# Negated maxima of a group of heads: three or six transfers in place of twelve

## What was changed

The nine query buffers become slices of one tensor, so that the rows of consecutive heads lie side by side in one partition. A store then takes one of the three parts for all heads of the group up to the end of the ring: 64 rows of 128 values in place of 16. Where the group runs over the end of the ring (six of the 16 groups) there is a second run of stores from buffer 0. The waits count the stores so issued.

```diff
+def neg_stores(g):
+
+    return sum(PARTS if HG * m % HR <= HR - HG else 2 * PARTS for m in range(g + 1))
...
-        qh = [sb(f"qh{r}", [STACK + PARTS, S], BF16) for r in range(HR)]
+        qs = sb("qs", [STACK + PARTS, HR, S], BF16)
+        qh = [qs[:, r, :] for r in range(HR)]
...
                 def put_neg(g):
                     sp.wait_ge(neg_done, 4 * (g + 1))
-                    for h in range(HG):
+                    first = HG * g % HR
+                    run = min(HG, HR - first)
+                    for h0, r0, heads in ((0, first, run), (run, 0, HG - run))[0:1 if run == HG else 2]:
                         for n in range(PARTS):
-                            sp.dma_start(qh[(HG * g + h) % HR][STACK + n:STACK + n + 1, :].rearrange(
-                                "a (t c) -> a t c", c=P), neg[g % 2][h * QT:(h + 1) * QT, n, :]).then_inc(neg_in, 16)
+                            sp.dma_start(qs[STACK + n:STACK + n + 1, r0:r0 + heads, :].rearrange("a h (t c) -> a (h t) c", c=P),
+                                         neg[g % 2][h0 * QT:(h0 + heads) * QT, n, :]).then_inc(neg_in, 16)
...
-                        dve.wait_ge(neg_in, 16 * HG * PARTS * (g - 1))
+                        dve.wait_ge(neg_in, 16 * neg_stores(g - 2))
...
-                        pe.wait_ge(neg_in, 16 * HG * PARTS * (g + 1))
+                        pe.wait_ge(neg_in, 16 * neg_stores(g))
```

## The program it belongs to

```python
qkv = jnp.einsum('bsm,qhdm->qbhsd', x, W_qkv)
Q, K, V = (qkv[0], qkv[1], qkv[2])
scores = jnp.einsum('bhqd,bhkd->bhqk', Q, K)
scores = jnp.where(causal_mask, NEG_INF, scores) * scale
attn = jax.nn.softmax(scores, axis=-1)
ctx = jnp.einsum('bhqk,bhkd->bhqd', attn, V)
```

## Where the time went without the edit

| | us |
|---|---|
| time, median of 3 (lowest to highest) | 3037.58 (3026.82 to 3042.08) |
| the profiled execution's own time | 3040.84 |
| its span in the trace | 3038.9 |
| TensorE matmul busy | 2626.2 (86%) |
| VectorE busy | 2210.4 (73%) |
| ScalarE busy | 1737.7 (57%) |
| second-pass matmuls (L1252): busy, idle before | 866.9, 125.7 |
| first-pass matmuls (L1178): busy, idle before | 922.1, 104.6 |

### One profiled run, no edit

One profiled execution on the slowest core, in us unless ns is written; L12 is line 12 of the kernel. 1 busy time (PEld: TensorE's weight loads), 2 busy tenths in 40 slices (PEclk: granted clock), 3 DMA queues, 4 the chain that ended last, 5 costly groups with the idle time before them and its releaser, 6 DMA issues. The chain is left out here.

```text
span 3038.9 us, 49478 instructions
## 1 busy us (share of the span) xinstructions
PE 2626.2 (86%) x16192; PEld 1315.9 (43%) x16192; DVE 2210.4 (73%) x5295; ACT 1737.7 (57%) x3557; POOL 643.8 (21%) x665
## 2 busy tenths in 40 slices
PE   6877899999889898988989898988988649999991
PEld 5761333333323332323333332332332349999990
DVE  6988888778687787868778686878751367767762
ACT  3650367667556565656656565655657327767760
POOL 2224333000010101011010101011010144655663
PEclk8995799999999999989999898999989759999995
DMA  4879778201313124030312313041210634555557
GB/s 149 284 274 280 282 284 300 71 25 51 92 35 79 50 65 110 8 110 23 95 47 68 84 34 101 20 106 41 63 48 15 189 122 80 90 89 88 88 80 238
DMA packets 219136, 331.30 MB, mean 109 GB/s; under 512 B 28752, under 2 KB 159312, under 8 KB 218896
## 3 DMA queue, kind: packets, MB, share of 16 engines
q1 hardware_dynamic: 139744, 170.69, 19.0%
q0 software_dynamic: 58032, 136.67, 17.5%
q10 hardware_dynamic: 21120, 20.97, 2.1%
HBM read 140.23 MB, written 187.20 MB: 108 GB/s over the span
## 5 line engine op out<-in xcount | busy, mean ns | idle before, releaser
L972 ACT ACTIVATE probs<-ps 128x512 f32<-128x512 f32 (+3 forms) x2560 | 1201.2, 539 | 883.2 <-PE ps L1256 419.7
L996 DVE TENSOR_REDUCE early<-ps 128x1 f32<-128x512 f32 x1536 | 1007.2, 685 | 258.3 <-PE ps L1178 221.4
L1178 PE MATMUL ps<-kh,qh 96*128 96x512 bf16 (+3 forms) x2560 | 922.1, 376 | 104.6 <-DVE early L996 43.1
L1252 PE MATMUL ps<-qh,kh 99*128 99x512 bf16 (+3 forms) x2560 | 866.9, 364 | 125.7 <-DMA qh<-neg 65.8
L1268 PE MATMUL ps<-probs,vs 128*32 128x512 f32 (+3 forms) x5120 | 627.9, 564 | 0.0
L1178 PEld LDWEIGHTS ps<-kh,qh 96*128 96x128 bf16 x2560 | 255.7, 101 | 765.1 <-DVE early L996 322.2
L992 DVE CUSTOM_DVE_ANT_0 junk<-ps,causal 128x128 bf16<-128x128 f32 (+3 forms) x1024 | 480.9, 484 | 70.6 <-PE ps L1178 64.9
L1252 PEld LDWEIGHTS ps<-qh,kh 99*128 99x128 bf16 x2560 | 253.1, 100 | 415.4 <-ACT probs L972 229.0
L908 POOL DMA_INDIRECT rows_out<-row,place_a x96 | 95.2, 992 | 1277.0 <-DVE place_a L695 1251.4
L1667 POOL DMA_INDIRECT acc<-y,to x156 | 250.3, 1605 | 119.2 <-ACT y L1722 73.4
L1256 PE MATMUL ps<-ident_b,causal_b 128*128 128x128 bf16 x1024 | 221.0, 227 | 0.0
(11 more groups left out here) (227 smaller groups left out, 2908.7 us busy)
## 6 DMA issues: line engine op xcount, KB each, us to landing
rows_out<-row POOLq DMA_DIRECT2D x129, 544.0 KB, 3.5
xg<-rows_out SPq DMA_DIRECT2D x39, 544.0 KB
v_ones<-vt SPq DMA_DIRECT2D x16, 1024.0 KB, 6.4
vs<-v_ones SPq DMA_DIRECT2D x16, 1024.0 KB, 6.7
contexts<-ctx_out SPq DMA_DIRECT2D x64, 256.0 KB
q_parts<-parts SPq DMA_DIRECT2D x32, 384.0 KB, 3.8
k_parts<-parts SPq DMA_DIRECT2D x32, 384.0 KB, 4.6
qh<-q_parts SPq DMA_DIRECT2D x64, 192.0 KB, 3.4
```

The source lines that it names most:

```text
L972: nc.scalar.activation(probs[u % PB][:, h, q0:TB], bank(s % SB)[:, q0:TB], ACT.Exp, scale=SCALE).then_inc(exp_done, 1)
L996: nc.vector.tensor_reduce(early[:, h, t, k0 // CW:k0 // CW + 1], tile, AX.X, ALU.max).then_inc(max_done, 1)
L1178: nc.tensor.matmul(tile[:, 0:w], qh[a % HR][0:STACK, t * P:(t + 1) * P], kh[a % HR][0:STACK, k0:k0 + w], start=True, stop=True).then_inc(m ...
L1252: mm = nc.tensor.matmul(bank(s % SB)[:, q0:TB], kh[a % HR][:, kt * P:(kt + 1) * P], qh[a % HR][:, j * TB + q0:(j + 1) * TB], start=True, s ...
```

## Expected

The prediction took the kernel to be bound by a transfer at the start of each four-head group, SyncE's twelve serial stores. From 3037.6 us it took 60 for the wait and 20 for the clock: 2958 us, range 2932 to 2990.

## Timing with the edit

The edit saved 2.8% of the run time.

The changed kernel took 2947.14 us in the median of 8 runs (2942.08 to 2952.75), the kernel before beside it 3030.32 us (3024.13 to 3043.21). The ratio is 0.9719, with a 95% interval of 0.9699 to 0.9739: 2.8% faster, about 83 us by the medians.

A forecast was written before the change was run, and what follows sets the result against it.

The forecast's parts named there:

- The wait: Start of each four-head group: fewer serial SyncE stores take off some 60 of 65.8 us of TensorE idle time.
- a small rest where the ring wraps: In the six wrapping groups, six issues take about 4.1 us; data there at 1324.4, before or just as TensorE arrives.
- The clock: Behind each boundary's idle time: 2.8 us of work lost to lower clock; at most 45 us back, 20 counted.
- the next limit: Behind the gap VectorE, busy 3.28 of 4 us, becomes the limit, so the clock term counts 20 us, not 45.
- the loads behind the stores: Loads for later groups, behind the stores on the queue, start earlier and are off the path; no size given.
- The sum: Whole kernel: 3037.6 less 60 for the wait and 20 for the clock gives 2958 us.
- The other side: Group-start stores of 64 rows into one partition issue and land four times as slowly: about 3060 us; slower given 0.02.

## Afterwards

### Why the prediction was right

The main cause: TensorE waited at the start of each of the 16 groups of heads for the last of twelve stores that SyncE issues one after the other at 0.59 us each. With three or six issues that wait fell from 65.8 to 4.0 us in all, and behind it the matmuls no longer run at half the clock, but in the first group. It is shown by the run that left the large stores and put stores of 16 rows ahead of them until there were twelve issues again: the wait came back to 70.9 us and the time to 1.0022 of that before (1.0008 to 1.0036).

- **The wait.** I took off about 60 of the 65.8 us, by an issue of 0.59 us and a landing of 1.7 us, and expected a small rest where the ring wraps. Measured: 61.8 us gone. Right, though of the 4.0 us that are left only 0.7 stand where the ring wraps; 3.28 us are in the first group, which I had not set apart. With six issues in every group the kernel took the same time (ratio to before 0.9698, against 0.9719 for the change) and 6.9 us of waiting, so six issues are already just short enough.
- **The clock.** I read that TensorE, after standing idle for 3.68 us, ran at 0.50 and then 0.79 of full clock for 8 us, allowed 45 us at most over all groups, but counted 20, since I expected VectorE to be the next limit. This term was too small. TensorE's busy time in the attention fell by 36.3 us for the same matmuls, and with the wait filled by unused matmuls, which kept the clock at 1.00, the old kernel took 0.9898 of its time (0.9876 to 0.9920), about 31 us less, though nothing useful started earlier. VectorE was not the limit: it was busy 3.28 and 3.42 of 4 us behind the new boundary, and TensorE all of the time.
- **What was given back.** I called the loads behind the stores off the path. But the last store of the softmax sums stands behind them on the same queue, VectorE needs those sums three times in the kernel, and TensorE then waits for VectorE. VectorE's three waits grew from 18.2 to 26.8 us and TensorE's behind them by the same 8.6 us. The two groups where they grew most (by 3.9 and 3.6 us) became only 1.2 and 2.3 us shorter, where an ordinary one became 6.4 us shorter. This is the step that failed, by 8.6 us. That the queue's order holds the sums back was read from the traces and not tried.
- **The sum.** In the traces' stretch of attention, which holds 15 of the 16 waits, 58.0 us from the wait and 36.3 from the clock, less 8.6 on the sums and with some 4 us less of other waits, make 89.5 us. By the medians the gain is 83 us; I had said 80. The clock was counted too low and the loss on the sums not at all, and the two errors pulled against each other, so that the sum came so close is in part luck. Of the 11 us between the predicted 2958 us and the measured 2947, 7 are the kernel before, whose median was 3037.6 us in the runs I had and 3030.3 beside the change.
- **The other side.** I named as the strongest danger that a store of 64 rows is issued and lands four times as slowly as one of 16. It is issued in 590 ns in place of 589; the median landing rose from 1.7 to 2.2 us, and the slack at most boundaries took that. The time of 3060 us that I gave it was also mis-worked: the six stores of a wrapping group hold the same 192 rows as twelve stores of before, so by a cost for each row they would have taken no longer. The layout alone, with the twelve stores kept, gave 0.9998 (0.9983 to 1.0013), so the place of the buffers has no part in it.

### What to carry to other kernels

Where several small transfers must all land before an engine goes on, read the number of issues on that queue times the time of one, and compare the last landing with the moment at which the engine would come; what lands earlier is free, as six issues against three showed here. Price a gap of TensorE by its idle time and by the granted clock behind it: here the second part was about half of the first (31 us beside 61.8). Then look at what stands behind the shortened work on the same queue, and at which transfers now start no earlier although their reader does.

### What the hardware showed

The time to issue a store on SyncE did not follow its bytes: 589 ns in the median for 16 rows of 256 bytes, 590 ns in the kernel whose stores have up to 64 rows (three full ones took 1.80 us in the boundary shown), but 252 ns for a single row. The packets of that queue tell more. The kernel before:

```profile
q1 hardware_dynamic: 139744, 170.69, 19.0%
```

the changed kernel:

```profile
q1 hardware_dynamic: 137728, 170.68, 19.8%
```

with the one-row stores ahead:

```profile
q1 hardware_dynamic: 137980, 170.71, 19.6%
```

and with the stores of 16 rows ahead:

```profile
q1 hardware_dynamic: 141760, 171.21, 19.2%
```

126 stores fewer, with the bytes unchanged, are 2016 packets fewer, 16 for each store; 126 one-row stores add 252 packets, 2 each; 126 stores of 16 rows add 4032, 32 each. So a store of 16 rows brings 16 packets beside its rows, a store of one row only one.

The Trainium skill's page "DMA: Bandwidth & Descriptors" (section "Why a DMA increments its semaphore by 16 and not by 1") says that such a transfer is spread over as many as 16 engines, by the sizes of its slowest dimensions, and that each engine used ends with a write to the semaphore. The packet counts agree: 16 and 16 for the 16 rows, 1 and 1 for the single row.

What makes the issue of a 16-row store 337 ns longer than that of a single row is not shown: the two differ in rows and in packets, and one went to the chip's own buffer, the other to DRAM. Neither rows nor bytes decide it alone, since the changed kernel's stores of `contexts` to DRAM, 128 rows and 256 KB each, took 335 ns in the median:

```profile
L796 SPq DMA_DIRECT2D contexts<-ctx_out x64: 320/335/3361, 347.3 to 2284.8; - x64
```
